# Attention and a gated step on one core: sums by transposes, an earlier copy of numerators, the variance step on VectorE, a new order behind attention

## The diff under test

- The eight products that turn the last chunk's sums of the softmax from a row into columns (stage "sums") are issued as transposes instead of matmuls with a 1 x 1 one.
- The norm of z of chunk 2 (stage "z_norm") moves out of the last round into the tail, behind "numerators", in which VectorE copies the numerators of head 1.
- Variance plus epsilon, for every norm of the kernel, is computed by VectorE behind its moments and no longer by GpSimd; GpSimd keeps the power.
- The stages of the tail have a new order: gate_i of chunk 1 comes first instead of gate_i of chunk 0, the three gates of chunk 3 come one after the other, "shift" and "x1" of chunk 3 come later, and others move by a few places.

```diff
--- before.py
+++ after.py
@@ -61,21 +61,22 @@
     in_rounds = {21: (("attn_moments", 0),), 22: (("x1_shifted", 0), ("z_moments", 0)), 23: (("z_norm", 0),),
                  24: (("attn_moments", 1),), 25: (("x1_shifted", 1), ("z_moments", 1)), 26: (("z_norm", 1),),
                  27: (("bias_rows", 0),), 29: (("attn_moments", 2),),
-                 30: (("x1_shifted", 2), ("z_moments", 2), ("shift", 2)), 31: (("z_norm", 2),)}
+                 30: (("x1_shifted", 2), ("z_moments", 2), ("shift", 2))}
 
 
 
     after = (
-        (("gate_i", 0), ("gate_g", 24), ("gate_f", 32), ("h_z", 50), ("mix", 61), ("c", 68), ("h", 88),
-         ("h_moments", 108), ("h_rstd", 122), ("h_norm", 139), ("y", 150)),
-        (("gate_g", 41), ("gate_i", 70), ("mix", 101), ("gate_f", 106), ("h_z", 123), ("c", 132), ("h", 145),
-         ("h_moments", 164), ("h_rstd", 178), ("h_norm", 192), ("y", 211)),
-        (("x1", 20), ("zT", 62), ("z_copy", 69), ("gate_i", 79), ("gate_f", 98), ("gate_g", 115), ("mix", 157),
-         ("h_z", 173), ("c", 176), ("h", 194), ("h_moments", 218), ("h_rstd", 232), ("h_norm", 247), ("y", 258)),
-        (("numerators", -5), ("sums", 9), ("out", 15), ("recips", 16), ("attn", 25), ("attn_moments", 49),
-         ("attn_rstd", 63), ("x1_shifted", 77), ("shift", 88), ("z_moments", 89), ("z_rstd", 102), ("z_norm", 121),
-         ("x1", 133), ("zT", 136), ("z_copy", 144), ("gate_g", 155), ("gate_i", 164), ("mix", 184), ("gate_f", 185),
-         ("c", 203), ("h_z", 204), ("h", 216), ("h_moments", 235), ("h_rstd", 248), ("h_norm", 265), ("y", 276)))
+        (("gate_i", 29), ("gate_g", 38), ("gate_f", 55), ("h_z", 64), ("mix", 66), ("c", 74), ("h", 92),
+         ("h_moments", 114), ("h_rstd", 129), ("h_norm", 146), ("y", 157)),
+        (("gate_i", 0), ("gate_f", 47), ("gate_g", 77), ("mix", 108), ("h_z", 120), ("c", 139), ("h", 148),
+         ("h_moments", 171), ("h_rstd", 186), ("h_norm", 205), ("y", 231)),
+        (("z_norm", 10), ("x1", 15), ("zT", 86), ("z_copy", 88), ("gate_g", 103), ("gate_i", 111), ("gate_f", 133),
+         ("mix", 164), ("c", 184), ("h_z", 185), ("h", 199), ("h_moments", 218), ("h_rstd", 233), ("h_norm", 255),
+         ("y", 266)),
+        (("numerators", -5), ("sums", 9), ("out", 19), ("recips", 21), ("attn", 31), ("attn_moments", 53),
+         ("attn_rstd", 67), ("x1_shifted", 83), ("z_moments", 94), ("z_rstd", 109), ("z_norm", 127), ("zT", 142),
+         ("z_copy", 145), ("gate_g", 159), ("gate_i", 168), ("gate_f", 176), ("mix", 191), ("c", 198), ("shift", 202),
+         ("h_z", 209), ("h", 222), ("x1", 240), ("h_moments", 242), ("h_rstd", 257), ("h_norm", 273), ("y", 284)))
 
     def tail(self):
         items = [(at, c, stage) for c, stages in enumerate(self.after) for stage, at in stages]
@@ -319,10 +320,7 @@
         @block.gpsimd
         def _(pool):
             def rstd_of(kind, c):
-                of, to = (attn_moments, attn_rstd) if kind == ALN else (moments, rstd)
-                pool.wait_ge(moments_ready[kind], c + 1)
-                nc.gpsimd.tensor_scalar(var_eps[:, 4 * c:4 * c + 4], of[:, 4 * c:4 * c + 4, 1], EPS, None,
-                                        ALU.add).then_inc(var_ready[kind], 1)
+                to = attn_rstd if kind == ALN else rstd
                 pool.wait_ge(var_ready[kind], c + 1)
                 nc.gpsimd.tensor_tensor(to[:, 4 * c:4 * c + 4], var_eps[:, 4 * c:4 * c + 4], minus_half[:, :],
                                         ALU.pow).then_inc(rstd_ready[kind], 1)
@@ -562,6 +560,9 @@
                 for j in range(4):
                     ins = nc.vector.bn_aggr(to[:, 4 * c + j, :], stats[:, 4 * c + j, :])
                 ins.then_inc(moments_ready[kind], 1)
+                ve.wait_ge(moments_ready[kind], c + 1)
+                nc.vector.tensor_scalar(var_eps[:, 4 * c:4 * c + 4], to[:, 4 * c:4 * c + 4, 1], EPS, None,
+                                        ALU.add).then_inc(var_ready[kind], 1)
 
             def normalise(kind, c, dst, src):
                 ve.wait_ge(rstd_ready[kind], c + 1)
@@ -1014,9 +1015,9 @@
                     pe.wait_ge(last_numer, 2)
                     for j in range(4):
                         for e in range(2):
-                            ins = nc.tensor.matmul(ps[:, SUMS, 2 * j + e:2 * j + e + 1],
-                                                   numer[DH:DH + 1, e * CH + j * P:e * CH + (j + 1) * P],
-                                                   ident[DH:DH + 1, DH:DH + 1], start=True, stop=True)
+                            ins = nc.tensor.transpose(ps[:, SUMS, 2 * j + e:2 * j + e + 1],
+                                                      numer[DH:DH + 1, e * CH + j * P:e * CH + (j + 1) * P],
+                                                      ident[DH:DH + 1, DH:DH + 1])
                     ins.then_inc(sums_full, 1)
                 elif stage == "out":
 
```

## The program it belongs to

```python
def layer(x):                                    # x: 2048 x 128, one batch
    x = x + layernorm(attention(layernorm(x)))   # 16 heads of 64
    return x + layernorm(gated(layernorm(x)))

def attention(x):
    q, k, v = split_heads(x @ W_w.T + W_b)
    p = softmax(q @ k.T * 64 ** -0.5)
    return join_heads(p @ v) @ out_w.T + out_b

def gated(z):                                    # one step from the state in_c for these shapes
    f = sigmoid(z @ wf.T + c0 @ uf.T + bf)
    i = sigmoid(z @ wi.T + c0 @ ui.T + bi)
    g = tanh(z @ wc.T + c0 @ uc.T + bc)
    c = f * c0 + i * g
    return tanh(z @ wo.T + c @ uo.T + bo)
# layernorm: (x - mean) / sqrt(var + 1e-5), without scale or shift
```

## Baseline

| | us |
|---|---|
| median of 3 | 1492.47 |
| lowest, highest | 1492.27, 1493.52 |
| profiled execution, own time | 1490.11 |
| its span | 1488.1 |
| PE busy | 1459.4 (98%) |
| VectorE (DVE) busy | 1377.9 (93%) |
| ScalarE (ACT) busy | 1157.9 (78%) |
| GpSimd (POOL) busy | 195.4 (13%) |

### Its profile

One profiled execution on the slowest core, in us unless ns is written; L12 is line 12 of the kernel. 1 busy time (PEld: TensorE's weight loads), 2 busy tenths in 40 slices (PEclk: granted clock), 3 DMA queues, 4 the chain that ended last, 5 costly groups with the idle time before them and its releaser, 6 DMA issues.

```text
span 1488.1 us, 31208 instructions
## 1 busy us (share of the span) xinstructions
PE 1459.4 (98%) x12693; PEld 1270.7 (85%) x12693; DVE 1377.9 (93%) x1483; ACT 1157.9 (78%) x1185; POOL 195.4 (13%) x143
## 2 busy tenths in 40 slices
PE   6999999999999999999999999999999999999997
PEld 3698998889988899888989899887888889999775
DVE  7899999999999999999999999999999999999877
ACT  4687877877787777878878787787788777887884
POOL 6100110011100010001100011000110001100142
PEclk9899999999999999999999999999999999999999
DMA  1002222112222211222210222211222220132221
GB/s 41 8 2 8 8 16 9 8 5 15 8 9 10 9 12 5 9 10 9 16 7 4 10 9 16 8 7 5 15 9 9 10 8 5 7 60 10 9 9 29
DMA packets 19551, 17.28 MB, mean 12 GB/s; under 512 B 10128, under 2 KB 15760, under 8 KB 19408
## 3 DMA queue, kind: packets, MB, share of 16 engines
q1 hardware_dynamic: 19408, 15.28, 19.7%
HBM read 5.71 MB, written 1.05 MB: 5 GB/s over the span
## 4 chain that ended last, share of the span: by engine, by line
PE 95%; DVE 3%; issue 1%; POOL 1%; ACT 0%; DMA 0%; SPq 0%; DVEq 0%; ACTq 0%
PE ps L813 47%; PE ps L783 32%; PE ps L855 8%; PE ps L920 6%; DVE chunk_max L603 1%; PE ps L946 1%; DVE xn L570 0%; DVE chunk_max L733 0%; DVE stats L559 0%; POOL rstd L327 0%; PE ps L951 0%; DMA x_first<-in_x_dram 0%; ACT probs L440 0%; PE ps L777 0%; POOL var_eps L324 0%
## 5 line engine op out<-in xcount | busy, mean ns | idle before, releaser
L440 ACT ACTIVATE probs<-ps 128x1024 f32<-128x1024 f32 x512 | 525.8, 1027 | 240.9 <-PE ps L783 240.9
L627 DVE TENSOR_TENSOR probs_lo<-probs,probs_hi 128x1024 fp32r<-128x1024 f32 x512 | 647.0, 1264 | 67.4 <-ACT probs_hi L447 56.5
L603 DVE TENSOR_REDUCE chunk_max<-ps 128x2 f32<-128x1024 f32 x496 | 603.2, 1217 | 1.5 <-PE ps L855 1.3
L447 ACT CAST probs_hi<-probs 128x1024 fp32r<-128x1024 f32 x512 | 537.7, 1050 | 16.6 <-ACT probs L440 0.4
L783 PE MATMUL ps<-staged 64*128 64x512 f32 x3072 | 480.2, 403 | 1.9 <-ACT probs L440 1.9
L813 PE MATMUL ps<-probs_hi,values_hi 64*128 64x512 f32 x2040 | 459.0, 404 | 0.6 <-ACT numer L523 0.4
L813 PE MATMUL ps<-probs_hi,values_lo 64*65 64x512 f32 x2040 | 445.5, 390 | 0.0
L813 PE MATMUL ps<-probs_lo,values_hi 64*128 64x512 f32 x2040 | 445.3, 389 | 0.0
L783 PEld LDWEIGHTS ps<-staged 64*128 64x128 f32 x3072 | 323.3, 185 | 46.2 <-ACT probs L440 11.6
L813 PEld LDWEIGHTS ps<-probs_lo,values_hi 64*128 64x128 f32 x2040 | 235.3, 184 | 54.9
L813 PEld LDWEIGHTS ps<-probs_hi,values_hi 64*128 64x128 f32 x2040 | 234.2, 184 | 23.2 <-issue 4.9
(11 more groups left out here) (103 smaller groups left out, 493.0 us busy)
## 6 DMA issues: line engine op xcount, KB each, us to landing
recip<-recip SPq DMA_DIRECT2D x31, 256.0 KB, 11.1
wp<-in_w_pair_dram SPq DMA_DIRECT2D x8, 257.0 KB, 2.7
x_first<-in_x_dram SPq DMA_DIRECT2D x4, 256.0 KB, 4.3
max_rows<-minus_max SPq DMA_DIRECT2D x64, 2.0 KB
out_dram<-xn SPq DMA_DIRECT2D x4, 256.0 KB, 2.3
ffn<-in_w_ffn_dram SPq DMA_DIRECT2D x1, 832.0 KB, 12.9
wo<-in_w_out_dram SPq DMA_DIRECT2D x8, 64.0 KB, 2.0
sums<-numer SPq DMA_DIRECT2D x31, 4.0 KB, 2.0
```

Source lines behind the costliest of these rows:

```text
L440: nc.scalar.activation(probs[:, g % 2, :].rearrange("p (b c) -> p b c", c=CH), ps[:, SC:SC + 2, :], ACT.Exp, scale=SCALE).then_inc(probs_r ...
L447: nc.scalar.copy(probs_hi[:, g % 4, :], probs[:, g % 2, :]).then_inc(hi_ready, 1)
L603: nc.vector.tensor_reduce(chunk_max[:, k % 2, :, t, c], ps[:, a:a + 2, :], AX.X, ALU.max).then_inc(aux_free, 2)
L627: nc.vector.tensor_tensor(probs_lo[:, g % 4, :], probs[:, g % 2, :], probs_hi[:, g % 4, :].bitcast(F32), ALU.subtract).then_inc(lo_ready, 1)
```

## On the chip

New time over old: 0.9975, so close to no change.

| | before | after |
|---|---|---|
| median | 1492.27 us (11 executions) | 1487.65 us (11 executions) |
| lowest, highest | 1489.36, 1493.52 | 1486.66, 1489.76 |
| profiled execution, own time | 1490.11 | 1487.38 |
| its span | 1488.1 | 1485.2 |

The ratio of after to before is 0.9975, with a 95% interval from 0.9966 to 0.9984: about 3.7 us faster, between 2.4 and 5.1 (that share of 1492.27). It is the ratio of the means; the two medians alone give 0.9969. Set against the 1492.47 us from which the forecast started, the ratio gives 1488.7 us.

A forecast was written before the change was run, and what follows sets the result against it. PE bounds the untouched middle; VectorE with PE paces the last 35 us. Waits of 4.5 less 1.5 staying and 0.7 for added operations save 2.3 us; 0.15 lost at the start leaves 2.2: 1490.2 us, range 1488.2 to 1492.0.

The forecast's parts named there:

- The late copy: Behind the numerators: copying head 1's numerators before the z norm removes a 2.3 us loss; attn's rescaling starts some 1.2 us earlier.
- The transposes: Sums ahead of the output matmuls: eight records instead of 16 take half of 1.9 us, about 0.95 us.
- The waits that fill: VectorE behind attention: of 4.5 us of waits (rstd 2.4, output matmuls 1.1, attn_rstd 1.0), 1.5 us stay.
- The variance step as a saving: Each norm's chain saves a trip to GpSimd; five more VectorE operations of about 145 ns behind attention cost 0.7 us.
- The new order: Tail behind attention: the new stage order puts the copy, mix and c into VectorE's 4.5 us of waits.
- The start: Kernel start: four more small operations between the moments and the first norm, one or two exposed, 0.15 us lost.
- The sum: Tail: 4.5 - 1.5 - 0.7 = 2.3 us saved; with the start's loss, 2.2 us less in all, 0.15% faster.
- The case called likeliest: Whole kernel: time within 0.2% of before, chance 0.62, against 0.33 for faster by over 0.2% and 0.05 for slower.
- The way to the other side: Tail: VectorE or ScalarE waits for gates later in PE's order, variance steps for their moments; 1 us lost, 1493.5 us.

## Review

### Why the prediction was right on its main path, too small in its size, and wrong on the variance step

In this part the tail is the time from PE's last numerator matmul to VectorE's last y, attn is VectorE's rescaling of the last chunk's outputs, and the z norm is the norm of z of chunk 2, which the change moves behind the copy.

The main cause of the shorter time is that the output matmuls of the last chunk no longer wait for VectorE's copy of head 1's numerators, together with sums that take 0.65 us instead of 1.94. With these two parts alone the tail went from 30.62 to 28.89 us; the whole change made it 28.05. With the z norm put back in front of the copy and the rest of the change kept, the tail was 29.62 us. That kernel took 0.9999 of the time before (0.9989 to 1.0008), but its tail is still 1.00 us shorter, so the ratio alone makes the copy look like the whole gain, which it isn't.

Point by point:

- *The late copy.* The prediction said that the z norm holds up the copy of head 1's numerators by 2.3 us, that the sums become the next limit, and that attn starts some 1.2 us earlier. The mechanism was right and the number short: attn started 1.72 us earlier, 2.66 us behind the numerators instead of 4.38.
- *The transposes.* This was the mis-sized term there: half of 1.9 us saved, 0.95, was expected, from half as many records. They also got shorter each, and 1.94 became 0.65 us, 1.29 saved. That is 0.34 of the 0.5 us by which attn came earlier than forecast; most of the rest is slack in the forecast's own sum, which let the sums end at 1456.45 and the outputs, 1.15 us long in the trace, only at 1457.8. With only the sums put back to matmuls attn started 1.28 us later. The two parts need each other: with the transposes and a late copy attn started at 4.23 us (and what that is earlier, 0.15 us, is an earlier z norm), with an early copy and slow sums at 3.94, with both at 2.66.
- *The waits that fill.* Of 4.5 us of waits of VectorE (for rstd of the norms, for the output matmuls, for attn_rstd) 1.5 were expected to stay. These waits kept 0.7 us, and two gaps added 0.2, so 0.9 stayed.
- *The variance step as a saving.* The prediction counted the saved trip to GpSimd among the gains, beside five operations of 145 ns on VectorE as its cost. There were six in the tail, of 170 ns, and beside the kernel that has the step on GpSimd they took 0.19 us of VectorE at four places and 0.07 at two, about 0.9 us where 0.7 was forecast. In the order of before, where VectorE waits for these norms, the step gains 0.68 us (26.24 to 25.56 from attn to the last y). In the new order the waits are filled already, and it costs 0.53 us (24.86 to 25.39). This step of the prediction failed: in the kernel as changed it is a loss. With the variance step put back to GpSimd alone the tail was 27.52 us instead of 28.05; the times of the two whole kernels, 0.9972 and 0.9975 of the time before, don't tell them apart.
- *The new order.* It was said to put the copy, mix and c into the waits. Beside the early copy and the transposes, and without the variance step, it gives 1.38 us (26.24 to 24.86 from attn to the last y), but on top of the variance step only 0.17. Both take away the same 1.9 us of waits, so their gains don't add.
- *The start.* About 0.15 us lost was expected. The first transposes began at 8.53 us instead of 8.36, behind one variance step. This start varied by 0.2 us between profiles of kernels that have the same code there (8.21 to 8.42 with the step on GpSimd, 8.53 to 8.70 with it on VectorE). Counted from the second moments it is 1.75 us instead of 1.53, so 0.22 are lost.
- *The sum.* 2.3 us were forecast for the tail and 2.57 measured: terms taken too small (transposes, waits) and one overrated (variance) cancelled in part, and that part of the closeness is luck. For the kernel 2.2 us were forecast, and the ratio says 3.7, between 2.4 and 5.1. Against the starting time of 1492.47 us that is 1488.7, inside the forecast range of 1488.2 to 1492.0 but near its end; the measured median itself, 1487.65, lies below the range. The case called likeliest, within 0.2%, isn't what the estimate of 0.25% says, though the interval reaches it.
- *The way to the other side.* VectorE was to wait for gates that come later. It hardly did: the gap ahead of c of chunk 0 is 0.12 us, with its gate ended at 1461.41 and c begun at 1461.51, and no other wait for a gate shows.

The forecast left out the part between the 2.57 us that the tail shows and the 3.7 of the ratio. The lower end of the interval, 2.4, admits the tail alone. The executions of both kernels fall into two groups. Of the 11 before, 5 took 1489.36 to 1490.53 us and 6 took 1492.27 to 1493.52; of the 11 after, 9 took 1486.66 to 1488.33 and 2 took 1489.50 and 1489.76. Between the medians of the like groups the change gives 2.8 us in both, near the tail's 2.57. The rest of the 3.7 is that fewer executions of the changed kernel fell into the later group. The profiles show where such a difference can arise, early in the kernel and far from the tail: in the changed kernel the numerators ended at 1454.46, and in the one with the z norm put back, which differs from it only behind that point, at 1456.28. The stretches from 32 to 40, 40 to 48 and 48 to 56 us (busy time and count of PE, weight loads, VectorE, ScalarE, GpSimd; then PE's granted clock) are these in the changed kernel,

```profile
32.00:40.00 8.00, 3.85 (x13) 1.43 (x12) 6.86 (x8) 2.11 (x3) 7.80 (x5) 0.67 0.01 2
40.00:48.00 8.00, 5.43 (x26) 3.29 (x28) 6.73 (x7) 3.40 (x4) 4.32 (x6) 0.69 0.12 33
48.00:56.00 8.00, 6.68 (x47) 3.96 (x47) 7.67 (x7) 5.11 (x6) 0.00 (x0) 1.00 0.00 0
```

and in the one with the z norm put back:

```profile
32.00:40.00 8.00, 4.04 (x15) 1.73 (x15) 6.58 (x9) 2.58 (x3) 7.77 (x6) 0.73 0.01 2
40.00:48.00 8.00, 6.02 (x26) 3.62 (x24) 6.73 (x6) 2.07 (x2) 4.86 (x6) 0.50 0.14 33
48.00:56.00 8.00, 6.80 (x36) 4.07 (x36) 6.87 (x7) 6.21 (x6) 0.00 (x0) 0.70 0.00 0
```

PE idles for half of the first stretch in both. Its granted clock then is 0.69 and 1.00 of full speed in the two later stretches in one, and 0.50 (the lower level, 1.2 of 2.4 GHz, throughout) and 0.70 in the other. In all seven profiles of this case the two go together. The three with 0.50 from 40 to 48 us ended the numerators at 1456.06 to 1457.14; the four others, with 0.67 to 0.71 there, ended them at 1454.46 to 1455.18. The three are the kernel with the z norm put back, the one with the variance step put back, and the one before with only the early copy and the transposes. I take this for the reason of the two groups, though no run tested it. What decides between the two courses, and whether any part of the change shifts their odds (2 of 11 against 6 of 11 can be chance), stays open. The kernel with the z norm put back has the same code as the changed one up to the last round, and its profile still went the other way.

### What to carry to other kernels

Two parts that sit on one join (here a copy and the sums, both ahead of the output matmuls) are to be priced together: each hides behind the other. The early copy with slow sums made attn 0.44 us earlier, the fast sums with a late copy nothing that can be put down to them, and both together 1.72. Two remedies for the same wait are to be priced one on top of the other: once a new order fills an engine's waits, an operation moved to that engine to shorten a chain costs more than it gives, 0.53 us here. Questions of a tenth of a per cent are better read from the length of the touched stretch than from the total, which varied by 2.5 to 4.2 us between executions of one kernel here.

### What the runs showed of the hardware

A transpose of one row of 128 values against a 1 x 1 one took one record with a weight load of 136 ns, at eight in 0.65 us; the same product as a matmul took two records, with weight loads of 186 ns, at sixteen in 1.94 us. So it is a third of the time and not half.

In the changed kernel, from 1454 us on, GpSimd's power of 128 x 4 values took 1.01 to 1.03 us next to VectorE's copy from PSUM or its operations with one input tensor in SBUF, and 1.38 to 1.45 where it began while VectorE ran an operation with two (mix, c or y: 1.38 at 1460.88, beside a mix that ended at 1461.39). Each of these four took longer than 1.03 us by what was left of VectorE's operation less 0.16 us (0.35 of 0.51 us at 1460.88). The other way round nothing of the kind shows: a c that VectorE began 0.17 us inside a power of 1.04 us took its usual 0.75 us. The Trainium skill, page "SBUF — State Buffer", section "Who interferes with whom", says that a VectorE instruction with two SBUF inputs contends with a GpSimd instruction that reads SBUF. The trace agrees, with the power 0.35 to 0.42 us longer beside such operations. It is also why, in the new order, the operation taken off GpSimd shortened the way from the moments to attn_rstd by only 0.12 us: the power took 1.38 us there, and 1.04 with the operation still on GpSimd. In the order of before, where the power took 1.51 us with the operation on GpSimd and 1.38 without it, the way got 0.60 us shorter.
